# Two load queues at the start, the mean of the query weights in halves behind the transposes of x, and longer packets for the context

### Which function is being tuned?

```python
h = layernorm(x)                                  # x: 8 x 56 x 256
q, k_new, v_new = h @ wq.T, h @ wk.T, h @ wv.T
k = concat([ctx, k_new], 1)                       # ctx: 8 x 1500 x 256, keys and values
v = concat([ctx, v_new], 1)
x = x + softmax(q @ k.T / 16) @ v @ wo.T
h = layernorm(x)
w = top_p_weights(softmax(h @ router_w.T), 0.9)   # 8 experts
for e in range(8):
    x = x + (silu(h @ gate_w[e].T) * (h @ up_w[e].T)) @ down_w[e].T * w[:, e]
```

### What does the change do?

ScalarE's queue now issues the load of x and the three parts of context item 1 at the start of the program; SyncE's queue keeps wq, context item 0 and all the rest. Only 112 partitions of x are loaded (448 KB where there were 512). TensorE no longer makes the mean of wq ahead of the transposes but behind them, in two halves of 128 columns; VectorE subtracts each half on its own, with three of the four token statistics of x ahead of it. The projection runs over output halves first and token halves second. Context columns from item 2 on come in two parts (one third, two thirds) in place of three, and context rows in two halves in place of three thirds. There is one warm-up matmul less.

```diff
-WARM = 10
+WARM = 9
+THIRDS, FRONT, WHOLE = ((0, 1), (1, 2), (2, 3)), ((0, 1), (1, 3)), ((0, 3),)
+COLUMN_PARTS = [THIRDS, THIRDS, FRONT, FRONT, FRONT, FRONT, FRONT, FRONT]
+RH = CH // 2
...
-        wq_mean = mb[:, 0:D]
+        wq_mean = [score_col[m][:, 0:P] for m in range(KD)]
...
             sp.dma_start(wq[:, :, :], wproj[:, 0]).then_inc(wq_in, 16)
-            sp.dma_start(x0[:, :, :], x).then_inc(x_in, 16)
...
             for part in range(SB):
-                for b in (0, 1):
-                    load_columns(b, part)
+                load_columns(0, part)
...
         def _(act):
+            act.dma_start(x0[0:PT, :, :], x_rows).then_inc(x_in, 16)
+            for part, c in enumerate(ring_parts(1)):
+                act.dma_start(ring[1][:, c], ctx_t[1][:, c]).then_inc(ring_in[1][part], 16)
...
-            dve.wait_ge(wq_in, 16)
-            dve.wait_ge(wq_mean_ps, 1)
-            mean = wq_mean.rearrange("p (a d) -> p a d", a=1).broadcast_to([P, KD, D])
-            dve.tensor_tensor(wq[:, :, :], wq[:, :, :], mean, ALU.subtract).then_inc(wq_ready, 1)
-            dve.wait_ge(x_in, 16)
-            layernorm(x0, 0, PAIRS, xn_ready)
+            dve.wait_ge(x_in, 16)
+            for n in range(PAIRS - 1):
+                token_stats(x0, n)
+            dve.wait_ge(wq_in, 16)
+            for m in range(KD):
+                dve.wait_ge(wq_mean_ps, m + 1)
+                c = slice(m * P, (m + 1) * P)
+                mean = wq_mean[m].rearrange("p (a d) -> p a d", a=1).broadcast_to([P, KD, P])
+                dve.tensor_tensor(wq[:, :, c], wq[:, :, c], mean, ALU.subtract).then_inc(wq_ready, 1)
+            link(token_stats(x0, PAIRS - 1))
+            aggregate(0, PAIRS)
+            normalize(x0, 0, PAIRS, xn_ready)
...
-            pe.wait_ge(wq_in, 16)
-            query_weight_mean()
             pe.wait_ge(x_in, 16)
             tokens_transposed(0)
             tokens_transposed(1)
-            pe.wait_ge(wq_ready, 1)
+            pe.wait_ge(wq_in, 16)
+            query_weight_mean(0)
+            query_weight_mean(1)
             project_queries(0)
             project_queries(1)
```

More of the change, by code:

```diff
@@ L193, in build @@
         ring_in = [[sem(f"ring_in{i}_{part}") for part in range(SB)] for i in range(TSLOTS)]
-        rows_in = [[sem(f"rows_in{i}_{part}") for part in range(SB)] for i in range(NSLOTS)]
+        rows_in = [[sem(f"rows_in{i}_{part}") for part in range(2)] for i in range(NSLOTS)]
         consts_ready, sel_ready = sem("consts_ready"), sem("sel_ready")
@@ L220, in build @@
         block = ctx.enter_context(nc.Block())
+        x_rows = x
         out_v = out.rearrange("(n h) s d -> (h s) n d", h=2)
@@ L233, in ring_parts, with columns_arrived @@
             if item < B:
-                return [slice(j * KD * SC, (j + 1) * KD * SC) for j in range(SB)]
+                return [slice(lo * KD * SC, hi * KD * SC) for lo, hi in COLUMN_PARTS[item]]
             return slice(0, WCOLS // 2), slice(WCOLS // 2, WCOLS)
+        def columns_arrived(eng, item, j):
+            parts = COLUMN_PARTS[item]
+            for part, (lo, hi) in enumerate(parts):
+                if lo == j:
+                    ring_arrived(eng, item, part)
         def ring_arrived(eng, item, part):
-            eng.wait_ge(ring_in[item % TSLOTS][part], 16 * (item // TSLOTS + 1))
+            users = [i for i in range(item % TSLOTS, item + 1, TSLOTS) if part < len(ring_parts(i))]
+            eng.wait_ge(ring_in[item % TSLOTS][part], 16 * len(users))
         def ring_item(e):
@@ L319, in load_rows @@
                     sp.wait_ge(pv_ps, (b - NSLOTS) // 2 + 1)
-                c = slice(part * GC * D, (part + 1) * GC * D)
+                c = slice(part * RH * D, (part + 1) * RH * D)
                 sp.dma_start(rows[b % NSLOTS][:, c], ctx_n[b, :, c]).then_inc(rows_in[b % NSLOTS][part], 16)
@@ L343, in _ @@
             for part in range(SB):
-                for b in (0, 1):
-                    load_columns(b, part)
+                load_columns(0, part)
             sp.dma_start(wkv[:, :, :, :], wproj[:, 1:3]).then_inc(wp_in, 16)
-            for part in range(SB):
+            for part in range(2):
                 load_columns(2, part)
@@ L351, in _ @@
             load_rows(1, 0)
-            load_rows(0, 1)
-            for part in range(SB):
+            for part in range(2):
                 load_columns(3, part)
@@ L356, in _ @@
             sp.dma_start(rws[:, :, :], rw).then_inc(rw_in, 16)
-            for b, part in ((1, 1), (0, 2), (1, 2)):
-                load_rows(b, part)
+            for b in (0, 1):
+                load_rows(b, 1)
             for b in (4, 5):
-                for part in range(SB):
+                for part in range(2):
                     load_columns(b, part)
-            for part in range(SB):
+            for part in range(2):
                 for b in (2, 3):
@@ L435, in _ @@
                     act.copy(xT[:, k, c], xT_banks[h][k][:, c]).then_inc(xT_act, 1)
[L436 to L439, removed]
+            for m in range(KD):
+                for h in range(2):
+                    c = slice(h * HT, (h + 1) * HT)
+                    act.wait_ge(q_ps, 2 * m + h + 1)
                     act.copy(qT[:, m, c], q_banks[h][m][:, c]).then_inc(q_act, 1)
@@ L882, in tokens_transposed, with query_weight_mean, project_queries @@
                         transpose(xT_banks[h][k][:, n * PT:(n + 1) * PT], x0[0:PT, n, k * P:(k + 1) * P], xT_ps if n % 2 else None)
-            def query_weight_mean():
+            def query_weight_mean(m):
                 for k in range(KD):
-                    ins = mm(wq_mean, average[:, :], wq[:, k, :], start=k == 0, stop=k == KD - 1)
+                    ins = mm(wq_mean[m], average[:, :], wq[:, k, m * P:(m + 1) * P], start=k == 0, stop=k == KD - 1)
                 ins.then_inc(wq_mean_ps, 1)
[L889 to L893, removed]
+            def project_queries(m):
+                pe.wait_ge(wq_ready, m + 1)
+                for h in range(2):
+                    pe.wait_ge(xT_act, 2 * h + 2)
+                    c = slice(h * HT, (h + 1) * HT)
                     for k in range(KD):
@@ L1051, in weighted_sum @@
                 pe.wait_ge(*((pt_dve, 2 * o + 1) if j % 2 else (pt_act, 2 * o + j // 2 + 1)))
-                rows_arrived(pe, 2 * o, j)
-                rows_arrived(pe, 2 * o + 1, j)
                 for c in range(GC * j, GC * (j + 1)):
+                    if c % RH == 0:
+                        rows_arrived(pe, 2 * o, c // RH)
+                        rows_arrived(pe, 2 * o + 1, c // RH)
                     for h in range(2):
@@ L1073, in _ @@
                 if n == 0:
-                    pe.wait_ge(q_act, 2)
+                    pe.wait_ge(q_act, 3)
                 for j in range(SB):
-                    ring_arrived(pe, 2 * n, j)
-                    ring_arrived(pe, 2 * n + 1, j)
+                    columns_arrived(pe, 2 * n, j)
+                    columns_arrived(pe, 2 * n + 1, j)
                     if n >= 1:
@@ L1222 @@
     ctx = np.asarray(ctx_2048)
-    xp = np.zeros((P, PAIRS, D), x.dtype)
-    xp[:PT] = x.reshape(PAIRS, PT, D).transpose(1, 0, 2)
+    xp = x.reshape(PAIRS, PT, D).transpose(1, 0, 2)
     proj = np.stack([np.asarray(w).T.reshape(KD, P, D).transpose(1, 0, 2)
```

### Where does the old version spend its time?

One profiled execution on the slowest core, in us unless ns is written; L12 is line 12 of the kernel. 1 busy time (PEld: TensorE's weight loads), 2 busy tenths in 40 slices (PEclk: granted clock), 3 DMA queues, 4 the chain that ended last, 5 costly groups with the idle time before them and its releaser, 6 DMA issues.

```text
span 203.3 us, 3382 instructions
## 1 busy us (share of the span) xinstructions
PE 196.5 (97%) x1213; PEld 161.1 (79%) x1213; DVE 135.4 (67%) x310; ACT 91.6 (45%) x190; POOL 5.0 (2%) x16
## 2 busy tenths in 40 slices
PE   7899999999999999999999999999999999999992
PEld 7746746646556768998999999999999999999981
DVE  0675553347548897976867787878787787877542
ACT  2333635305305576575644636354454636353331
POOL 7200000000000000000000000000000000000000
PEclk9999999999999999999999999999999999999998
DMA  4999999999999999400988593691998500000003
GB/s 145 414 409 412 407 403 406 409 407 406 408 415 408 407 416 419 174 0 4 29 225 138 118 230 18 196 155 7 313 42 26 21 5 0 0 0 0 3 0 90
DMA packets 11440, 41.09 MB, mean 202 GB/s; under 512 B 1376, under 2 KB 2592, under 8 KB 11424
## 3 DMA queue, kind: packets, MB, share of 16 engines
q1 hardware_dynamic: 11184, 40.65, 64.9%
q10 hardware_dynamic: 240, 0.23, 0.4%
HBM read 39.03 MB, written 0.46 MB: 194 GB/s over the span
## 4 chain that ended last, share of the span: by engine, by line
PE 91%; DVE 3%; POOL 2%; ACT 2%; issue 1%; DVEq 0%; POOLq 0%
PE scores L966 29%; PE ptb L1002 17%; PE ob L1056 10%; PE scores L1084 10%; PE ob L966 8%; PE ptb L868 3%; PE mb L1044 2%; PE ptb L929 1%; PE scores L868 1%; PE tail L1105 1%; PE ob L1067 1%; PE ptb L895 1%; PE ob L919 1%; PE ptb L1014 1%; PE mb L868 1%
## 5 line engine op out<-in xcount | busy, mean ns | idle before, releaser
L509 ACT CAST hhi<-rows 128x448 fp32r<-128x448 f32 (+1 forms) x33 | 18.2, 554 | 51.1 <-DVE rows L796 44.9
L802 DVE TENSOR_TENSOR hlo<-rows,hhi 128x448 fp32r<-128x448 f32 (+1 forms) x33 | 20.1, 611 | 19.5 <-ACT hhi L509 19.3
L966 PE MATMUL scores<-x2hi,whi 128*128 128x448 f32 (+1 forms) x116 | 30.5, 344 | 0.1
L966 PE MATMUL scores<-x2lo,whi 128*128 128x448 f32 (+1 forms) x116 | 29.9, 338 | 0.0
L966 PE MATMUL scores<-x2hi,wlo 128*128 128x448 f32 (+1 forms) x116 | 29.7, 337 | 0.0
L681 DVE TENSOR_TENSOR wlo<-ring,whi 128x768 fp32r<-128x768 f32 x28 | 26.8, 957 | 2.6
L1002 PE MATMUL ptb<-hhi,wlo 128*128 128x448 f32 (+1 forms) x70 | 24.0, 343 | 0.0
L1002 PE MATMUL ptb<-hlo,whi 128*128 128x448 f32 (+1 forms) x70 | 23.9, 342 | 0.0
L1002 PE MATMUL ptb<-hhi,whi 128*128 128x448 f32 (+1 forms) x70 | 23.9, 342 | 0.0
L429 ACT CAST whi<-ring 128x768 fp32r<-128x768 f32 x28 | 23.3, 832 | 0.0
L966 PEld LDWEIGHTS scores<-x2hi,whi 128*128 128x128 f32 x116 | 20.3, 188 | 2.3 <-issue 0.9
(11 more groups left out here) (194 smaller groups left out, 258.0 us busy)
## 6 DMA issues: line engine op xcount, KB each, us to landing
rows<-ctx_n SPq DMA_DIRECT2D x24, 512.0 KB, 12.9
ring<-ctx_t SPq DMA_DIRECT2D x24, 500.0 KB, 9.1
ring<-wffn SPq DMA_DIRECT2D x14, 768.0 KB, 8.9
rows<-w32T SPq DMA_DIRECT2D x6, 224.0 KB, 11.3
first<-wffn SPq DMA_DIRECT2D x1, 768.0 KB, 16.2
first<-wffn SPq DMA_DIRECT2D x2, 384.0 KB, 15.8
x<-xp SPq DMA_DIRECT2D x1, 512.0 KB, 5.3
wkv<-wproj SPq DMA_DIRECT2D x1, 512.0 KB, 10.4
```

Source lines behind the costliest of these rows:

```text
L509: act.copy(hhi[b % 2][:, t], hid[b % 2][:, t]).then_inc(hhi_done, 1)
L802: dve.tensor_tensor(hlo[b % 2][:, t], hid[b % 2][:, t], hhi[b % 2][:, t].bitcast(F32), ALU.subtract).then_inc(hlo_done, 1)
L966: ins = mm(dst, w[k], xx[:, k, t], start=n == 0, stop=n == 3 * KD - 1)
```

### How long did it take before?

| what | value |
|---|---|
| time, median of 3 runs (lowest to highest) | 205.24 us (205.17 to 205.52) |
| the profiled execution's own time | 205.15 us |
| its span, first to last instruction | 203.3 us |
| mean granted TensorE clock | 0.996 |
| TensorE matmul busy | 196.5 us (97%) |
| VectorE, ScalarE, GpSimd busy | 135.4, 91.6, 5.0 us |
| DMA rate in the slices from 5 to 81 us | 403 to 419 GB/s |

### Did it help?

Slower: a run takes 1.1% more time than it did.

| what | before | after |
|---|---|---|
| time, median of 6 runs (lowest to highest) | 205.28 us (205.14 to 205.52) | 207.89 us (206.46 to 208.75) |
| ratio to before, 95% interval | | 1.0111 (1.0087 to 1.0136) |
| span of the profiled execution, its own time | 203.3 us, 205.15 us | 206.8 us, 208.75 us |
| span and mean granted TensorE clock, each run | | 206.8 (0.989), 204.5 (0.996), 205.9 (0.992), 204.7 (0.996), 206.0 (0.991), 206.1 (0.992) |
| first matmul of the scores starts | 10.95 us | 13.38 us |

The kernel became 1.1% slower, by 2.6 us in the median, and its runs spread over 2.3 us where they had spread over 0.4. The last row of runs shows a pattern: the two runs with a mean clock of 0.996 took 206.46 and 206.69 us, the four with 0.989 to 0.992 took 207.84 us and more. The profiled execution is the slowest of the six.

What follows compares the result with a forecast made beforehand. It took TensorE to bound the kernel, at 91% of the span. x at 5.7 us plus 5.7 us of work (4.38 + 1.53 - 0.20) put the first score at 11.4 us, 0.45 later, less a little slack: 205.6 us, range 204.9 to 206.4.

Steps and rivals of the forecast that it cites:

- sign: Whole kernel: slower, 205.6 us forecast; slower by over 0.2% given 0.47, within 0.2% 0.36, faster by over 0.2% 0.17.
- The sum of the prediction: Kernel start: x lands at 5.7 us plus 5.7 us of work, so first score at 11.4 us, 0.45 us later.
- That x would land at 5.7 us, 0.8 us sooner: Load of x at the start: issued about 0.45 us sooner beside wq, sharing DMA engines, landing estimated at 5.7 us.
- x for the only load that TensorE waits for: First 75 us of TensorE's waits: the only load named there is x.
- That the mean behind the transposes adds 1.53 - 0.20 us: From x to first score: 4.38 us plus 1.53 for the mean, less 0.20 us of hidden wait for ScalarE's copies.
- 0.19 us for a matmul of the warm-up: Price of each of the mean's eight matmuls, from warm-ups of that shape: 3.83 / 20 = 0.19 us.
- That a shift of the first score is carried to the end almost whole: Whole kernel: TensorE sets the time nearly everywhere, so the first score's 0.45 us delay reaches the end, less a little slack.
- That longer packets bring nothing: Context loads: longer packets should bring nothing, as TensorE never waits for that stream.
- The two rivals of the prediction: Landing of x at the start: at 4.8 us for 204.8 us in all, or 6.4 us for 206.4; no separate chances given.
- That a second queue fills the slow ramp of the DMA engines and x lands at 4.8 us: Start loads, strongest way to a faster time: first score at 10.5 us, 204.8 us in all; no chance of its own given.
- That the shared engines hold x until 6.4 us, for 206.4 us: Start loads: shared DMA engines delay x to 6.4 us, 206.4 us in all; no chance of its own given.

### Why was the prediction right in its sign and too low in its size?

**The main cause.** The small matmuls that make the mean of the query weights used to run in the wait between the landings of the weights (wq) and of x. Now they stand in line between the transposes and the projection, behind two loads that land together at 6.5 and 6.7 us; TensorE idles ahead of them, and in four of six runs, told by their mean clock and time, part of what follows ran at half clock. In the profiled execution the first score starts at 13.38 in place of 10.95 us. These 2.43 us add up from three terms: x is used 0.29 us later (6.86 against 6.57 us); from x to the first score at full clock it takes 5.23 us, measured with five more warm-ups, against 4.38 us before, so 0.85 us for the mean in line; and at half clock it took 6.52 us, 1.29 us more. In the whole time, the clock is the larger half: with TensorE kept busy up to the landing of x by five more warm-ups, and nothing else changed, the kernel took 206.56 us against 207.89; the other 1.1 us, to the 205.42 us that the kernel before took beside it, are the loads and the mean in line. These two are not a sum: with x alone moved to ScalarE's queue the kernel took 206.15 us, with the place of the mean alone changed 206.21 us in the quickest of four runs, and in either case the mean no longer has a wait to run in.

**The sum of the prediction.** It put the first score at 5.7 + 5.7 = 11.4 us, and it came at 13.38 us. x was used at 6.86 us, 1.2 us later than forecast; the work behind it, at full clock, took 5.23 us, 0.5 us less; and the clock, which the sum did not have, cost 1.3 us. The sign rests on the mean in line, which is there. That two of the errors oppose each other is luck.

**That x would land at 5.7 us, 0.8 us sooner: wrong, and the step that failed first.** It landed at 6.7 us. The prediction saw that the engines are shared, and then charged x only a little for it. From 2 to 5 us, DMA moved 681 KB before (180, 150 and 351 GB/s over one microsecond each) and 602 KB after (164, 213, 225): a second queue brought no more bytes in this stretch, it divided them (over all profiled kernels, 575 to 621 KB with two queues and 585 to 681 with one). With x alone moved to ScalarE's queue, wq took 5.9 us to land in place of 4.6, and the kernel 206.15 us against 205.41. By the packets in the traces, the last one of wq ended at 5.76 us (before at 4.95) and the last one of x, now 64 KB smaller, at 5.91 us (before at 6.20). So the bytes of x were there 0.3 us sooner, and yet it counted as landed 0.2 us later: the semaphore that TensorE waits for came 0.8 us behind the last packet, where it had come 0.3 us behind it. That gap was 0.77 to 0.93 us in all five kernels with two queues and 0.32 to 0.36 us in the three with one; no run shows what makes it. The Trainium skill says in "DMA: Bandwidth & Descriptors", section "Issuing engines are not separate DMA queues", that DMAs started from different engines run on the same 16 DMA engines and interleave, and that only the time to issue them is saved. The traces agree: x was issued 0.46 us sooner, and the last packets of the two loads ended within 0.15 us of each other.

The prediction also took x for the only load that TensorE waits for. Before, the mean waited for wq as well: it started at 5.44 us, wq had landed at 5.3 us, and the view put the wait down to GpSimd.

**That the mean behind the transposes adds 1.53 - 0.20 us: the mechanism right, the size off on both sides.** The price was 0.19 us for a matmul of the warm-up, a mean over twenty of them. That row mixes two speeds: a warm-up matmul takes 421 ns at first and 275 ns later on. At full clock the eight matmuls of the mean took 1.07 us and made the way from x to the first score 0.85 us longer; at half clock they took 1.94 us. With the place of the mean changed alone, the kernel took 206.21 us in one run and 207.5 to 207.8 us in three, against 205.41 us.

**What the prediction left out: the clock, its largest missing term.** It counted work and waits, and took each duration as fixed. After 2.09 us without work, and 0.7 us of transposes at full speed, the granted clock went from 1.00 to 0.50 between 7 and 8 us, and back to 1.00 at 11 us. Before the change TensorE was never idle for longer than 0.62 us between its first warm-up and the first score, since the mean parted the wait for wq from the wait for x. The fall also fits the spread of the runs over 2.3 us: two of six runs of the changed kernel had a mean clock of 0.996 and took 206.46 and 206.69 us, near the 206.56 us of the kernel with more warm-up. Idle time alone does not decide it: with x alone moved, TensorE idled for 1.79 us, and the profiled execution still ran its mean at full clock. The Trainium skill's page "TensorE: Matmul & The Clock Gate", section "What's actually happening", says that half rate is the default and that activity releases it; the warm-up rows, 421 ns first and 275 ns later, agree.

**That a shift of the first score is carried to the end almost whole: right, and more than whole.** 2.43 us at the first score became 3.5 us at the end. The rest came between 41 and 72 us, where TensorE waited for context: the scores went on at 58.06 us, when a part of context columns had landed at 57.97 us. SyncE's queue waited 33.8 us for TensorE to free the score inputs, before 23.9 us, and DMA moved only 285 GB/s between 24 and 28 us where it had moved 395. The runs point to the coarser parts in a kernel that starts late. In three kernels with coarse parts the delay grew from the first score to the weighted sum at 68 to 71 us: from 2.43 to 3.48 us in the changed kernel, from 2.44 to 3.02 us with its mean put back ahead, from 1.41 to 1.62 us with more warm-up. In three kernels with thirds it did not grow at all (1.07 us with both loads moved, 1.10 with x alone moved, 2.32 with the mean alone moved). This part is argued, not isolated: the coarse parts were not run on a late start by themselves.

**That longer packets bring nothing: right where the start is not late.** Alone they gave 205.48 us against 205.42, with 18% fewer packets, 9423 against 11440. Between 20 and 48 us the DMA rate was 403 to 418 GB/s where it had been 395 to 411, and TensorE waited for these loads in neither. In the changed kernel, which starts late, it did wait for them, as told above.

**The two rivals of the prediction.** That a second queue fills the slow ramp of the DMA engines and x lands at 4.8 us is refuted: there were no more bytes from 2 to 5 us, and x landed at 6.7 us. That the shared engines hold x until 6.4 us, for 206.4 us, is close to what came: with the clock held the changed kernel took 206.56 us.

### What carries over to other kernels?

Where two loads are needed one after the other, and the first has work to hide the second, leave them in one queue in the order of need: a second queue let both land at about the time of the later one, and cost 0.7 us here with x moved alone. Before work is moved out of a wait, ask what the engine will do in that wait: here the mean ahead of x came for free, and without it TensorE idled for 2.1 us ahead of x and ran the next microseconds at half clock; five more warm-ups gave 1.3 us back. That it was the mean that kept the clock up before is argued, not shown. And take a price for a matmul from a row at one clock, by its least and median duration, not from a mean over the warm-up.

### What did the runs show of the hardware?

- A granted clock of 1.00 in a view can stand for a stretch without a record. With the mean ahead and two queues it read 1.00 from 5 to 11 us, while matmuls of 128 columns took 421 ns, against 275 ns with more warm-up; the first record of that trace is at 10.29 us, and the matmuls are fast from about there. The warm-ups of every kernel began at 421 ns or more under a reading of 1.00, and in all eight traces the first record begins where the durations fall. The Trainium skill warns in "TensorE: Matmul & The Clock Gate", section "Seeing it yourself", that the records of the clock have been seen to be unreliable. Here the records that are there fit the durations, and what misleads is where none is. Durations of one shape settle it.
- The clock can rise sooner or later under the same work: TensorE's program is the same up to 5.4 us in the kernel before and in the one with the mean moved alone, but the profiled execution of the first had fast warm-ups by 4.2 us, and that of the second had none by 5.6 us and took 207.48 us. Two queues with x alone moved gave five runs at 206.1 to 206.3 us and one at 207.44; with 1.79 us idle the profiled one of these still ran its mean in 1.10 us, as before.
- With a load on each of two queues, the semaphore of wq and of x came 0.77 to 0.93 us behind the last packet of its load, in five kernels; with both on one queue it came 0.32 to 0.36 us behind it, in three. The end of the bytes is not the landing.
